# Graph layer with gated update: the joint summing stage with its sums by src put four steps ahead, and the sort's bond loads put ahead of its row loads

## Chip, cores and metric

One Trainium2 chip, one core. The metric is the device time of one execution in microseconds, as the median over several executions. Engines are named TensorE (PE, with PEld for its weight loads), VectorE (DVE), ScalarE (ACT), GpSimd (POOL) and SyncE (SP).

## What is computed

A gated graph layer, a residual and a normalisation, and then a bond message layer, over 12,500 nodes of 128 features and 412,500 edges sorted by `dst`. What the change touches is the two segment sums of the first layer (sums of rows of x over edges, by `dst` and by `src`) and the sorting of edge records by `src` that comes before:

```python
h = feat                                            # x, 12500 x 128
feat_in, feat_out = h @ W_in.T + b_in, h @ W_out.T + b_out
a_in = _seg_mean(feat_in[src], dst, N)              # by dst: gather rows of src
a_out = _seg_mean(feat_out[dst], src, N)            # by src: needs edges in order of src
a = jnp.concatenate((a_in, a_out), axis=1)
h = _gru_cell(a, h, w_ih, w_hh, b_ih, b_hh)
...
x = _layernorm(x + h)
x = _layernorm(x + bond_messages(x, edge_index, edge_attr_64))
```

The kernel sums x itself and applies the weights to the sums.

## The kernel before

The program is a row of stages with a barrier behind each: counts and tables, `sum_in_first`, `sort_records`, `sum_rest`, `node_update`, `messages`, `finish`. The edges are cut into slots of 128, each of which lies in one block of 128 nodes.

`sum_in_first` and `sum_rest` each do half of the sums by `dst`: GpSimd gathers the 128 rows of x of a slot by an indirect DMA, VectorE makes a one-hot matrix of the slot's local node numbers, TensorE multiplies both into a PSUM bank, and VectorE adds the bank to the block's row of `acc`.

`sort_records` writes one record per edge (ids, bond, x of dst, a one) into its place in the order by `src`, in `edges_a` and `edges_b`, with one indirect DMA of GpSimd per slot (L1110). For that SyncE and ScalarE each load four of the eight bonds of a group (`load_bonds`, L913 and L1068), SyncE loads rows of ids that VectorE needs to find the places (`load_rows`, L906), and ScalarE fills the records (L1075, L1078). SyncE's loop (L933 to L942) is one queue in program order.

`sum_rest`, the joint stage, runs 208 steps. A step u has eight gathered slots by `dst` and five windows by `src`: a window is 512 records of `edges_a` or `edges_b`, 4 per partition, loaded by one DMA (L1158). The engines' parts of a step:

- GpSimd (L1244): waits for the step's ids and for TensorE to be done with the gather buffers of four steps before (`s_agg_in`, which starts four steps ahead), then issues eight gathers (L1252). There are 32 gather buffers, four steps.
- SyncE (L1165): loads the five windows of step u once TensorE has summed windows of u-2 (two sets of window buffers), waits until sums by dst of u-3 are made, and loads the ids of step u+5, both planes (the rows to gather, and the local numbers) with one DMA (L1149).
- VectorE, per turn u: `add_in(u)`, eight adds into `acc` (L1211); `add_out(u)`, five adds into `sum_out` (L1220); `prepare_out` for step u+2, which waits for its windows, subtracts (L1196) and compares (L1200), for three and then two windows; `prepare_in` for step u+2 (L1188). The block numbers of both kinds come by one load of 13 values (L1231). The loop body is eight steps.
- TensorE, per turn: `sum_in(u)`, eight matmuls (L1284), and `sum_out(u+1)`, 20 matmuls (L1272).

At the start VectorE zeroes `sum_out` (L1181) and GpSimd waits for that. The semaphores that the change speaks of are `s_hot_in` (one-hot rows by dst made), `s_agg_in` and `s_agg_out` (sums made), `s_g` (one per gather buffer) and `s_win` (windows landed).

Of the kernel before, what the change touches and what calls it, by code (L numbers as in the profile page):

```python
# [5 lines left out]
I32 = mybir.dt.int32  # L6
# [5 lines left out]
P = 128  # L12
# [834 lines left out]
def sort_records(c):  # L847
# [48 lines left out]
    with nc.Block() as block:  # L896
        @block.sync
        def _(sp):
# [31 lines left out]
            for part in range(SPARTS):  # L930
                if part:
                    sp.wait_ge(c.s_copy[part + 1], 16)
                with sp.Fori(part * (TURNS_R // SPARTS), (part + 1) * (TURNS_R // SPARTS)) as i:  # L933
                    for g in range(LOOK):
                        u = i * LOOK + g
                        sp.wait_ge(s_hot, u * 4 + 12)
                        load_rows(u + 2, g % 2)
                        sp.wait_ge(s_sc[2 * (g % GRPS)], i * (2 * QUAD * 16) + g // GRPS * (QUAD * 16))
                        load_bonds(u, 2 * (g % GRPS))
                        if g % GRPS == 2:  # L940
                            sp.wait_ge(s_xv, i * (2 * LONG) + (g // GRPS * 2 * QUADS + XV_0))
                            load_ids(i * 2 + (g // GRPS + 1), (g // GRPS + 1) % 2)  # L942
# [174 lines left out]
def sum_rest(c):  # L1117

    nc = c.nc
    s_zero, s_step, s_go = c.sem("s_zeroed"), c.sem("s_steps"), c.sem("s_go")  # L1120
    s_ids, s_win, s_g = c.sems("s_ids_in", LOOK), c.sems("s_windows_in", 4), c.sems("s_gathered", DEEP)
# [3 lines left out]
    W, AHEAD = D + 1, 5  # L1125
    IN_BANKS, OUT_BANKS = ((0, 3), (3, 6), (6, HALF)), ((0, 3), (3, QPS))
    NI, NO = len(IN_BANKS), len(OUT_BANKS)
    IN_0, OUT_0, ADDED_IN_0, ADDED_OUT_0 = GRPS * NI, 2 * NO, HALF, 2 * QPS
# [13 lines left out]
    ids = [c.small[:, 128 + n * 2 * HALF:128 + (n + 1) * 2 * HALF].rearrange("p (f k) -> p f k", k=HALF) for n in range(LOOK)]  # L1142
    out_bank = [c.bank[0:2], c.bank[2:4]]
    in_bank = c.bank[4:7]
    with nc.Block() as block:
        @block.sync
        def _(sp):
            def load_ids(u, g):
                sp.dma_start(ids[g].rearrange("p f k -> p (f k)"),  # L1149
                             c.slots_d[:, bass.ds(u + B_GROUP, 1), GATHER * HALF:(LOCAL + 1) * HALF]  # L1150
                             .rearrange("p o w -> p (o w)")).then_inc(s_ids[g], 16)
# [12 lines left out]
            for n, edges in enumerate(c.edges):  # L1164
                with sp.Fori(n * (QSTEPS // 2 // LOOK), (n + 1) * (QSTEPS // 2 // LOOK)) as i:  # L1165
                    for g in range(LOOK):
                        u = i * LOOK + g
                        load_windows(u, g % 2, edges)
                        sp.wait_ge(s_agg_in, u * NI + (IN_0 - (LOOK - AHEAD - 1) * NI))
                        load_ids(u + AHEAD, (g + AHEAD) % LOOK)  # L1170
            for k in range(2):
                load_windows(QSTEPS + k, k, c.edges[1])
            for g in range(LOOK):
                sp.wait_ge(s_ids[g], 16 * (QSTEPS // LOOK + (1 if g < AHEAD else 0)))

        @block.vector
        def _(dve):
            step = Chain(dve, s_step)
            nc.vector.memset(near[:, :, D:W], 1.0).then_inc(s_zero, 1)
            nc.vector.memset(far[:, :, D:W], 1.0).then_inc(s_zero, 1)  # L1180
            nc.vector.memset(c.sum_out, 0.0).then_inc(s_zero, 1)  # L1181
            nc.vector.tensor_copy(c.iota_p, c.iota).then_inc(s_zero, 1)
            dve.wait_ge(s_zero, 4)

            def prepare_in(i, g, ahead=0):
                a, b = g % 2 * HALF, (g % 2 + 1) * HALF
                dve.wait_ge(s_ids[g], 16 * i + (16 * ahead + 16))
                nc.vector.tensor_tensor(hot_in[:, a:b, :], ids[g][:, 1, :].unsqueeze(2).to_broadcast([P, HALF, P]),  # L1188
                                        c.iota_p.unsqueeze(1).to_broadcast([P, HALF, P]), ALU.is_equal).then_inc(s_hot_in, 1)

            def prepare_out(i, g, h, ahead=0):
# [3 lines left out]
                dve.wait_ge(s_win[2 * (g % 2) + h], i * (8 * LOOK * (b - a)) + 16 * (b - a) * (LOOK // 2 * ahead + g // 2 + 1))  # L1195
                step.link(nc.vector.tensor_tensor(  # L1196
                    lo.rearrange("p (j k) -> p j k", k=QW), win[:, first + a:first + b, :, 0],
                    c.blk_s[:, bass.ds(i * (LOOK * QPS) + ((g + LOOK * ahead) * QPS + a), b - a)]
# [15 lines left out]
            def add_out(u, g, blocks):  # L1214
                for h, (a, b) in enumerate(OUT_BANKS):
                    dve.wait_ge(s_agg_out, u * NO + (OUT_0 + h + 1))
                    for j in range(a, b):
                        to = c.sum_out[:, bass.ds(blocks[HALF + j], 1), :].rearrange("p o d -> p (o d)")
                        dve.wait_ge(s_acc_out, u * QPS + (ADDED_OUT_0 + j))
                        nc.vector.tensor_tensor(to, out_bank[g % 2][h][:, (j - a) * W:(j - a + 1) * W], to,  # L1220
                                                ALU.add).then_inc(s_acc_out, 1)

            for g in range(2):
                for h in range(NO):
                    prepare_out(0, g, h)
                prepare_in(0, g)
            with dve.Fori(0, QSTEPS // LOOK) as i:
                step.loop(i, LOOK * NO)
                for g in range(LOOK):
                    u, g2, ahead = i * LOOK + g, (g + 2) % LOOK, (g + 2) // LOOK  # L1230
                    blocks = slot_values(c, mybir.EngineType.DVE, S_BLOCKS, u * MIX, HALF + QPS)  # L1231
                    add_in(u, blocks)
                    add_out(u, g, blocks)
                    for h in range(NO):
                        prepare_out(i, g2, h, ahead)
                    prepare_in(i, g2, ahead)
            step.end(QSTEPS // LOOK)
            dve.wait_ge(s_acc_in, HS + ADDED_IN_0)
            dve.wait_ge(s_acc_out, QSTEPS * QPS + ADDED_OUT_0)

        @block.gpsimd
        def _(pool):
            pool.wait_ge(s_zero, 4)
            with pool.Fori(0, QSTEPS // LOOK) as i:  # L1244
                for g in range(LOOK):
                    pool.wait_ge(s_ids[g], 16 * i + 16)
                    for r, (a, b) in enumerate(IN_BANKS):
                        pool.wait_ge(s_agg_in, i * (LOOK * NI) + (NI * g + r + 1))
                        pool.sem_inc(s_go, 1)
                        for k in range(a, b):  # L1250
# [3 lines left out]
                                in_offset=bass.IndirectOffsetOnAxis(ap=ids[g][:, 0, k:k + 1].bitcast(I32), axis=0),  # L1254
# [3 lines left out]
        def _(pe):  # L1258
# [4 lines left out]
            pe.wait_ge(s_zero, 4)  # L1263
# [13 lines left out]
            def sum_in(i, g):  # L1277
                u = i * LOOK + g
                pe.wait_ge(s_hot_in, u + 1)
                for r, (a, b) in enumerate(IN_BANKS):  # L1280
                    pe.wait_ge(s_acc_in, u * HALF + b)
                    for k in range(a, b):
                        pe.wait_ge(s_g[g % GRPS * HALF + k], 16 * (LOOK // GRPS) * i + 16 * (g // GRPS + 1))
                        last = nc.tensor.matmul(in_bank[r][:, (k - a) * W:(k - a + 1) * W], hot_in[:, g % 2 * HALF + k, :],  # L1284
                                                gath[g % GRPS * HALF + k], start=True, stop=True)
                    last.then_inc(s_agg_in, 1)

            sum_out(0, 0)
            with pe.Fori(0, QSTEPS // LOOK) as i:
                for g in range(LOOK):  # L1290
                    sum_in(i, g)
                    sum_out(i * LOOK + (g + 1), (g + 1) % LOOK)
# [862 lines left out]
```

## Time and profile before

| what | us |
|---|---|
| median of 3 runs (lowest to highest) | 13780.42 (13775.32 to 13793.6) |
| the profiled execution's own time | 13790.1 |
| its span, first to last instruction | 13788.4 |

| engine | busy us | share of the span |
|---|---|---|
| GpSimd | 9705.6 | 70% |
| TensorE (matmul) | 8650.6 | 63% |
| VectorE | 8351.6 | 61% |
| ScalarE | 2713.3 | 20% |

The shares are averages over stages with different limits, so a stage has to be looked at by itself. Times in the views are counted from the span's start. A row of a timeline gives start, length, engine, line, operation, and in brackets the idle time before it and what ended that; SPq is an issue by SyncE's queue, L524 the helper that loads values into registers.

### The profile page before, as it was taken

To read this page: it belongs to the slowest core of one execution; us is meant where nothing else is said; L and a number is where in the kernel's file an instruction comes from. 1 tells how busy PE (TensorE), PEld (TensorE's weight loads), DVE (VectorE), ACT (ScalarE), POOL (GpSimd) and SP (SyncE) were. 2 spreads that over 40 slices of the span, in tenths; PEclk is the share of its full clock that TensorE was granted. 3 is DMA by queue.
4 is the path that set the end of the run, shared out by engine and by line. 5 is a ranking of instruction groups with operands and counts; after the bars stand their busy time and mean duration, and the time that the engine had idled before them with its cause. 6 is when DMAs were issued, how large, how long until landed. Compare 5 with 4: busy or idle time off the path is not lost. (4 is left out here: it accounts for less than half of the span.)

```text
span 13788.4 us, 248865 instructions
## 1 busy us (share of the span) xinstructions
PE 8650.6 (63%) x53687; PEld 7661.1 (56%) x53688; DVE 8351.6 (61%) x29389; ACT 2713.3 (20%) x7251; POOL 9705.6 (70%) x10125
## 2 busy tenths in 40 slices
PE   3777776333333333333577777797888888888876
PEld 2555554333333333333577777556777777777775
DVE  6555555666666666666677777554444455444444
ACT  0000000111111111111000000154444444444444
POOL 3777776777777777777777777306777777777774
PEclk9555555555656555666788888898999999999998
DMA  5822223666666666666677777513333334333336
GB/s 178 308 54 54 54 54 84 197 198 196 199 196 199 197 199 196 199 196 199 174 187 186 186 186 186 95 52 76 80 79 79 80 88 94 80 79 80 79 79 82
DMA packets 2665496, 1884.08 MB, mean 137 GB/s; under 512 B 1375795, under 2 KB 2460371, under 8 KB 2664784
## 3 DMA queue, kind: packets, MB, share of 16 engines
q1 hardware_dynamic: 1505269, 806.75, 22.1%
q0 software_dynamic: 377360, 782.89, 19.9%
q10 hardware_dynamic: 782662, 292.60, 8.8%
q14 instruction: 183, 1.49, 0.0%
q8 instruction: 22, 0.36, 0.0%
HBM read 1509.53 MB, written 483.44 MB: 145 GB/s over the span
## 5 line engine op out<-in xcount | busy, mean ns | idle before, releaser
L1846 POOL DMA_INDIRECT p<-q_rows,small x3432 | 3250.1, 947 | 1643.5 <-issue 1000.0
L1051 PE MATMUL bank<-p,ring 128*128 x6656 | 1549.0, 426 | 2714.7 <-DVE ring L972 2711.5
L1051 PEld LDWEIGHTS bank<-p,ring 128*128 128x128 f32 x6656 | 1437.8, 328 | 2826.1 <-issue 2826.1
L1110 POOL DMA_INDIRECT edges_a<-ring,small x1664 | 1635.7, 983 | 563.1 <-issue 441.4
L1110 POOL DMA_INDIRECT edges_b<-ring,small x1664 | 1632.5, 981 | 507.6 <-issue 441.1
L799 POOL DMA_INDIRECT ring<-in_x,ring x1664 | 1573.9, 946 | 533.7 <-issue 530.0
L1884 PE MATMUL bank<-ring 128*128 128x256 f32 x3432 | 1205.4, 437 | 766.4 <-DVE p L1796 766.1
L830 PE MATMUL bank<-ring 128*128 128x129 f32 x3328 | 1240.3, 491 | 617.8 <-DMA ring<-in_x,ring 525.1
L1252 POOL DMA_INDIRECT ring<-in_x,small x1352 | 1278.7, 946 | 463.2 <-issue 411.3
L1272 PE MATMUL bank<-p,ring 128*128 128x129 f32 x8360 | 1194.3, 312 | 525.1 <-DVE ring L1200 525.1
L1272 PEld LDWEIGHTS bank<-p,ring 128*128 128x128 f32 x8360 | 1157.7, 226 | 562.5 <-issue 562.5
L830 PEld LDWEIGHTS bank<-ring 128*128 128x128 f32 x3328 | 834.1, 314 | 975.7 <-DMA ring<-in_x,ring 675.9
L1075 ACT COPY ring<-small 128x16 f32<-128x16 f32 x832 | 175.4, 211 | 5860.8 <-issue 3698.3
L1806 DVE TENSOR_TENSOR acc<-bank,acc 128x129 f32 x3424 | 998.8, 292 | 460.6 <-issue 28.2
L1796 DVE TENSOR_TENSOR p<-bank,p 128x512 f32<-128x512 f32 x858 | 553.0, 686 | 1134.7 <-DMA p<-q_rows,small 1133.4
L1888 PEld LDWEIGHTS bank<-p,ring 128*128 128x128 f32 x6864 | 1169.6, 213 | 125.6
L1888 PE MATMUL bank<-p,ring 128*128 x6864 | 1158.2, 296 | 0.0
L1884 PEld LDWEIGHTS bank<-ring 128*128 128x128 f32 x3432 | 589.1, 215 | 845.9 <-DVE p L1796 845.9
L1938 ACT ACTIVATE p<-p 128x128 f32<-128x128 f32 x3424 | 1047.2, 389 | 54.0 <-DVE p L1796 6.5
L744 DVE TENSOR_TENSOR acc<-bank,acc 128x129 f32 x1664 | 486.5, 292 | 938.1 <-PE bank L830 783.3
L1002 DVE CAST small<-small 128x4 int32<-128x4 f32 x832 | 158.9, 191 | 1385.8 <-DMA edges_a<-ring,small 691.5
L1903 PE MATMUL bank<-p,ring 128*128 128x129 f32 x6848 | 931.6, 283 | 21.5 <-DVE acc L1806 16.2
(289 smaller groups left out, 14195.4 us busy)
## 6 DMA issues: line engine op xcount, KB each, us to landing
p<-rows_by_slot SPq DMA_DIRECT2D x418, 928.0 KB
p<-edges_b SPq DMA_DIRECT2D x530, 262.0 KB
p<-edges_a SPq DMA_DIRECT2D x520, 262.0 KB
bonds_by_dst<-in_bond ACTq DMA_DIRECT2D x5, 20625.0 KB, 159.1
ring<-edges_a ACTq DMA_DIRECT2D x1792, 33.0 KB
p<-q_rows,small POOLq DMA_INDIRECT x3432
ring<-edges_b ACTq DMA_DIRECT2D x1664, 33.0 KB
ring<-bonds_by_dst ACTq DMA_DIRECT2D x1672, 32.0 KB
```

What stands on the lines that cost most here:

```text
L799: pool.indirect_dma_start(out=gath[:, at, 0:D], out_offset=None, in_=c.ins["x"], in_offset=bass.IndirectOffsetOnAxis(ap=ids[g][:, GATHER, ...
L830: last = nc.tensor.matmul(sums[g % 2][r][:, (k - a) * W:(k - a + 1) * W], hot[g % 2][:, k, :], gath[:, at, :], start=True, stop=True)
L1051: last = nc.tensor.matmul(found[q][:, j, :], hot_t[g % GRPS][:, QUAD * h + j, :], x, start=True, stop=True, skip_group_check=True)
L1110: pool.indirect_dma_start(out=c.edges[s], out_offset=bass.IndirectOffsetOnAxis(ap=pos[:, k:k + 1], axis=0), in_=rec[:, k, :], in_offset=No ...
L1252: pool.indirect_dma_start(out=gath[at][:, 0:D], out_offset=None, in_=c.ins["x"], in_offset=bass.IndirectOffsetOnAxis(ap=ids[g][:, 0, k:k + ...
L1272: last = nc.tensor.matmul(out_bank[g % 2][h][:, (j - a) * W:(j - a + 1) * W], hot_out[:, at * QW + k, :], win[:, at, k, 2:2 + W], start=(k ...
L1806: nc.vector.tensor_tensor(dst, sums[r][:, (k - a) * (D + 1):(k - a + 1) * (D + 1)], dst, ALU.add).then_inc(s_acc, 1)
L1846: pool.indirect_dma_start(out=gath[g][:, k, :], out_offset=None, in_=c.q_dram, in_offset=bass.IndirectOffsetOnAxis(ap=gidx[g][:, k:k + 1], ...
L1884: nc.tensor.matmul(x_bank[q][:, r * 2 * D:(r + 1) * 2 * D], bond_t[n][:, pair, :], wide, start=True, stop=False, skip_group_check=True)
L1888: last = nc.tensor.matmul(x_bank[q][:, j * D:(j + 1) * D], hot_t[n][:, QUAD * q + j, :], p, start=False, stop=True, skip_group_check=True)
L1903: last = nc.tensor.matmul(sums[r][:, (k - a) * (D + 1):(k - a + 1) * (D + 1)], onehot[g][:, k, :], msg[g % 2][:, k, :], start=True, stop=T ...
L1938: nc.scalar.activation(msg[n][:, k, 0:D], gath[g][:, k, :], ACT.Relu, scale=msg[n][:, k, D:D + 1]).then_inc(s_msg, 1)
```

## The change

1. In the loop of `sort_records`, SyncE loads the bonds of group u first, and then waits for VectorE and loads the rows of u+2.
2. In `sum_rest` the sums by src run four steps ahead of those by dst (`LEAD`): turn u adds dst sums of u and src sums of u+4, prepares windows of u+6 and one-hot rows by dst of u+2. TensorE does `sum_in(u)` and `sum_out(u+5)`. A prologue does the first four src steps, and the last eight turns are written out.
3. The ids are split: the rows to gather (`ids`, eight buffers) and the local numbers (`local`, four buffers), each with a DMA of its own. SyncE loads, for step v, windows of v, locals of v once `s_hot_in` has reached v, and ids of v+5 once the gathers of v-3 have landed. `s_hot_in` starts at 3.
4. The loops of VectorE and TensorE have four steps instead of eight. VectorE loads its block numbers with two loads, of 8 and of 5 values.
5. `sum_out` is zeroed by ScalarE, and VectorE waits for that ahead of its first add by src. GpSimd waits for ids alone.

```diff
@@ sort_records, SyncE
                         u = i * LOOK + g
+                        sp.wait_ge(s_sc[2 * (g % GRPS)], i * (2 * QUAD * 16) + g // GRPS * (QUAD * 16))
+                        load_bonds(u, 2 * (g % GRPS))
                         sp.wait_ge(s_hot, u * 4 + 12)
                         load_rows(u + 2, g % 2)
-                        sp.wait_ge(s_sc[2 * (g % GRPS)], i * (2 * QUAD * 16) + g // GRPS * (QUAD * 16))
-                        load_bonds(u, 2 * (g % GRPS))
@@ sum_rest, SyncE
+            def load_locals(u, n):
+                sp.dma_start(local[n], c.slots_d[:, bass.ds(u + B_GROUP, 1), LOCAL * HALF:(LOCAL + 1) * HALF]
+                             .rearrange("p o w -> p (o w)")).then_inc(s_loc[n], 16)
...
-                        u = i * LOOK + g
-                        load_windows(u, g % 2, edges)
-                        sp.wait_ge(s_agg_in, u * NI + (IN_0 - (LOOK - AHEAD - 1) * NI))
-                        load_ids(u + AHEAD, (g + AHEAD) % LOOK)
-            for k in range(2):
-                load_windows(QSTEPS + k, k, c.edges[1])
+                        v, last = i * LOOK + g, (g - 3) % GRPS * HALF + HALF - 1
+                        load_windows(v, g % 2, edges)
+                        sp.wait_ge(s_hot_in, v)
+                        load_locals(v, g % TURN_V)
+                        sp.wait_ge(s_g[last], i * (16 * LOOK // GRPS) + 16 * ((g - 3) // GRPS + 1))
+                        load_ids(v + AHEAD, (g + AHEAD) % LOOK)
@@ sum_rest, VectorE
+            dve.sem_inc(s_hot_in, HOT_0)
-            nc.vector.memset(c.sum_out, 0.0).then_inc(s_zero, 1)
...
+            def turn(i, g, most=QSTEPS):
+                u = i * TURN_V + g
+                add_in(u, blocks_in(u))
+                if g + LEAD < most:
+                    add_out(u + LEAD, g, blocks_out(u + LEAD))
+                for h in range(NO):
+                    if g + LEAD + 2 < most:
+                        prepare_out(i, (g + LEAD + 2) % TURN_V, h, (g + LEAD + 2) // TURN_V)
+                if g + 2 < most:
+                    prepare_in(i, (g + 2) % TURN_V, (g + 2) // TURN_V)
...
+            dve.wait_ge(s_blank, 1)
+            for v in range(LEAD):
+                add_out(v, v, blocks_out(v))
+                for h in range(NO):
+                    prepare_out(0, (v + 2) % TURN_V, h, (v + 2) // TURN_V)
+            with dve.Fori(0, TURNS_S - 2) as i:
+                step.loop(i, TURN_V * NO)
+                for g in range(TURN_V):
+                    turn(i, g)
...
@@ sum_rest, ScalarE, GpSimd, TensorE
+            nc.scalar.activation(c.sum_out.rearrange("p b d -> p (b d)"),
+                                 c.ones_f[:, 0:1].to_broadcast([P, (NB + 1) * W]), ACT.Copy, scale=0.0).then_inc(s_blank, 1)
...
-            pool.wait_ge(s_zero, 4)
...
+            for v in range(LEAD + 1):
+                sum_out(v, v)
+            with pe.Fori(0, TURNS_S - 2) as i:
+                for g in range(TURN_V):
                     sum_in(i, g)
-                    sum_out(i * LOOK + (g + 1), (g + 1) % LOOK)
+                    sum_out(i * TURN_V + (g + LEAD + 1), g + LEAD + 1)
```

How this moves instructions, at three places. An ISA row is a wait or a register step.

SyncE in the joint stage, from the last window load of a step to the first of the next; before:

```order
L1158 DMA p<-edges_a 128x4x131
L1169 ISA
L1149 ISA
L1149 DMA small<-dst_slot_ids 128x16
L524 ISA
L524 TENSOR_LOAD tab
L1156 ISA
L1158 ISA
L1158 DMA p<-edges_a 128x4x131
```

and with the change:

```order
L1167 DMA p<-edges_a 128x4x131
L1159 ISA
L1159 DMA small<-dst_slot_ids 128x8
L1180 REGISTER_ALU
L1155 ISA
L1155 DMA small<-dst_slot_ids 128x8
L524 ISA
L524 TENSOR_LOAD tab
L1165 ISA
L1167 ISA
L1167 DMA p<-edges_a 128x4x131
```

There are now two small DMAs with a wait each between two steps' windows: L1159 loads the locals behind the wait for `s_hot_in`, L1155 the ids behind the wait for a gather.

VectorE in a turn of the joint stage, from the last add by dst (into `acc`) to the first add by src (into `p`, which holds `sum_out`); before:

```order
L1211 TENSOR_TENSOR acc<-bank,acc 128x129
L1216 ISA
L1219 ISA
L1220 ISA
L1220 TENSOR_TENSOR p<-bank,p 128x129
```

and with the change:

```order
L1222 TENSOR_TENSOR acc<-bank,acc 128x129
L524 ISA
L524 TENSOR_LOAD tab
L1227 ISA
L1230 ISA
L1231 ISA
L1231 TENSOR_TENSOR p<-bank,p 128x129
```

A second load of block numbers stands between the two kinds of adds.

SyncE in the sort's loop, around the row load (`rows_by_slot`) of its first group; before:

```order
L933 ISA
L906 ISA
L906 DMA p<-rows_by_slot 128x8x232
L938 REGISTER_ALU
L524 ISA
L524 TENSOR_LOAD tab
L913 ISA
L913 DMA ring<-bonds_by_dst 128x64
```

and with the change:

```order
L913 DMA ring<-bonds_by_dst 128x64
L938 ISA
L906 ISA
L906 DMA p<-rows_by_slot 128x8x232
```

The four bond loads (L913) now stand ahead of the row load and of its wait.

## Rows read from the trace of the kernel before

**Rows 1.** Busy time (and count) of PE, PEld, DVE, ACT, POOL; clock, DMA, GB/s; sort, joint.

```profile
2343.00:6661.00 4318.00, 1549.05 (x6656) 1437.81 (x6656) 2868.86 (x15953) 535.39 (x1664) 3268.26 (x3328) 0.59 0.66 197
6661.00:8844.00 2183.00, 1608.94 (x11688) 1554.53 (x11688) 1685.13 (x3758) 0.00 (x0) 1573.85 (x1664) 0.87 0.72 180
```

**Rows 2.** Costliest groups: busy, mean ns, idle before, releaser; the joint stage's gathers.

```profile
L1252 POOL DMA_INDIRECT ring<-in_x,small x1352 | 1278.7, 946 | 463.2 <-issue 411.3 <-PE bank L1284 51.9
```

**Rows 3.** Timeline of VectorE: one turn of the joint stage.

```profile
7535.16 2.04 DVE L1220 TENSOR_TENSOR p<-bank,p 128x129 f32 x5
...
7538.98 0.16 DVE L1196 TENSOR_TENSOR small<-p,blk_s 128x8 f32<-128x8 f32 x1
7539.17 1.22 DVE L1200 TENSOR_TENSOR ring<-small,bank 128x1024 f32<-128x1024 f32 x1
7540.31 1.22 DVE L1188 TENSOR_TENSOR ring<-small,bank 128x1024 f32<-128x1024 f32 x1
7541.44 3.34 DVE L1211 TENSOR_TENSOR acc<-bank,acc 128x129 f32 x8
7544.83 2.04 DVE L1220 TENSOR_TENSOR p<-bank,p 128x129 f32 x5
```

**Rows 4.** Waits from 6661 to 8700: us in total, times, longest.

```profile
DVE acc L1211 <- issue: 78.3, 26, 4.5
```

**Rows 5.** SyncE's timeline in the joint stage, and waits from 6660 to 8840.

```profile
7165.52 3.56 SPq L1158 DMA_DIRECT2D p<-edges_a  x5
7169.37 0.37 SPq L1149 DMA_DIRECT2D small<-dst_slot_ids  x1
...
SPq L1158 <- PE bank L1272: 874.4, 195, 11.7
...
DVE small L1196 <- DMA p<-edges_b: 29.7, 5, 13.0
```

**Rows 6.** Timeline of the joint stage's start.

```profile
6660.90 2.25 SPq L1149 DMA_DIRECT2D small<-dst_slot_ids  x5
...
6663.69 10.70 DVE L1181 MEMSET p<- 128x12771 f32 x1 [2.60 <-issue]
6664.38 3.72 SPq L1158 DMA_DIRECT2D p<-edges_a  x5
...
6674.62 0.17 DVE L1196 TENSOR_TENSOR small<-p,blk_s 128x12 f32<-128x12 f32 x1
...
6675.73 0.98 POOL L1252 DMA_INDIRECT ring<-in_x,small  x1 [23.42 <-issue]
...
6684.54 0.95 POOL L1252 DMA_INDIRECT ring<-in_x,small  x1 [0.31 <-issue]
...
6689.63 0.80 PE L1284 MATMUL bank<-ring 128*128 128x129 f32 x2 [0.62 <-DMA ring<-in_x,small]
```

**Rows 7.** Line L524, the register loads: count, ns shortest/median/longest, 6660 to 8700.

```profile
L524 SPq TENSOR_LOAD <-tab x202: 516/1069/1106, 6663.4 to 8694.6; - x101
L524 DVEq TENSOR_LOAD <-tab x199: 1087/1093/1353, 6681.3 to 8695.3; - x199
```

**Rows 8.** DMA engines: busy tenths of 6664 to 6676; gathers' share over 6660 to 8840.

```profile
DMA  0000006789999999999999740027599999899999
...
q0 software_dynamic: 53248, 109.16, 21.4%
```

**Rows 9.** Timeline of GpSimd near the joint stage's end.

```profile
8753.10 0.94 POOL L1252 DMA_INDIRECT ring<-in_x,small  x1 [26.46 <-PE bank L1284]
```

**Rows 10.** Timeline of the sort's start.

```profile
2353.05 0.68 SPq L926 DMA_DIRECT2D tab<-dst_slot_blocks  x1
...
2362.65 1.89 SPq L913 DMA_DIRECT2D ring<-bonds_by_dst  x4
...
2367.53 0.21 ACT L1075 COPY ring<-small 128x16 f32<-128x16 f32 x1 [2136.33 <-DMA ring<-bonds_by_dst]
...
2369.13 0.99 POOL L1110 DMA_INDIRECT edges_a<-ring,small  x1 [55.82 <-ACT ring L1078]
```

More of the change, by code:

```diff
@@ L1124, in sum_rest @@
                                                 c.sem("s_out_added"))
-    W, AHEAD = D + 1, 5
+    s_blank = c.sem("s_blanked")
+    W, AHEAD, LEAD = D + 1, 5, 4
     IN_BANKS, OUT_BANKS = ((0, 3), (3, 6), (6, HALF)), ((0, 3), (3, QPS))
     NI, NO = len(IN_BANKS), len(OUT_BANKS)
-    IN_0, OUT_0, ADDED_IN_0, ADDED_OUT_0 = GRPS * NI, 2 * NO, HALF, 2 * QPS
+    OUT_0, ADDED_IN_0, ADDED_OUT_0, HOT_0 = 2 * NO, HALF, 2 * QPS, 3
+    IN_0 = GRPS * NI
+    TURNS_S = QSTEPS // TURN_V
+    assert LEAD == TURN_V and TURNS_S * TURN_V == QSTEPS
     NEAR = 26
@@ L1141, in sum_rest @@
     lo_out = c.small[:, 24:24 + QPS * QW]
-    ids = [c.small[:, 128 + n * 2 * HALF:128 + (n + 1) * 2 * HALF].rearrange("p (f k) -> p f k", k=HALF) for n in range(LOOK)]
+    ids = [c.small[:, 128 + n * HALF:128 + (n + 1) * HALF] for n in range(LOOK)]
+    local = [c.small[:, 256 + n * HALF:256 + (n + 1) * HALF] for n in range(TURN_V)]
     out_bank = [c.bank[0:2], c.bank[2:4]]
@@ L1148, in load_ids @@
             def load_ids(u, g):
[L1149 to L1150 removed]
+                sp.dma_start(ids[g], c.slots_d[:, bass.ds(u + B_GROUP, 1), GATHER * HALF:(GATHER + 1) * HALF]
                              .rearrange("p o w -> p (o w)")).then_inc(s_ids[g], 16)
+            def load_locals(u, n):
+                sp.dma_start(local[n], c.slots_d[:, bass.ds(u + B_GROUP, 1), LOCAL * HALF:(LOCAL + 1) * HALF]
+                             .rearrange("p o w -> p (o w)")).then_inc(s_loc[n], 16)
             def load_windows(u, g, edges):
@@ L1225, in _ @@
                     prepare_out(0, g, h)
+            for g in range(2):
                 prepare_in(0, g)
[L1227 to L1237, printed above, removed]
+            dve.wait_ge(s_blank, 1)
[7 more added lines that the diff above has]
+                    turn(i, g)
+            step.end(TURNS_S - 2)
+            for i in range(TURNS_S - 2, TURNS_S):
+                for g in range(TURN_V):
+                    turn(i, g, QSTEPS - i * TURN_V)
             dve.wait_ge(s_acc_in, HS + ADDED_IN_0)
             dve.wait_ge(s_acc_out, QSTEPS * QPS + ADDED_OUT_0)
+        @block.scalar
+        def _(act):
+            nc.scalar.activation(c.sum_out.rearrange("p b d -> p (b d)"),
+                                 c.ones_f[:, 0:1].to_broadcast([P, (NB + 1) * W]), ACT.Copy, scale=0.0).then_inc(s_blank, 1)
+            act.wait_ge(s_blank, 1)
         @block.gpsimd
         def _(pool):
-            pool.wait_ge(s_zero, 4)
             with pool.Fori(0, QSTEPS // LOOK) as i:
@@ L1277, in sum_in @@
             def sum_in(i, g):
-                u = i * LOOK + g
-                pe.wait_ge(s_hot_in, u + 1)
+                u = i * TURN_V + g
+                pe.wait_ge(s_hot_in, u + (HOT_0 + 1))
                 for r, (a, b) in enumerate(IN_BANKS):
```

36 lines of the change are left out of this document (23 added, 13 removed).

## Prediction

> **What bounds the kernel now.** I read the busy time by stage first, then the costliest groups, one turn of the joint stage engine by engine, and last its start and its end. The stages stand one behind the other, with a barrier between, so a stage's change is the kernel's change. The joint stage (`sum_rest`) fills 6661 to 8844, that is 2183 us [rows 1]. GpSimd issues 1664 gathers there [rows 1], at 946 ns each, with 0.30 us of issue between two (411.3 us over 1352, [rows 2]): 1.25 us a gather, 10.0 us a step of eight, 2082 us in all. The reader is to see that this nearly is the stage, and that VectorE stands right behind it: one turn, from the first sum by src to the next, goes from 7535.16 to 7544.83, 9.67 us, without a hole [rows 3], and at each of the 26 loop branches VectorE stands still some 3 us more (78.3 us at 26 places, [rows 4]). Eight turns are so 8 x 9.7 + 3 to 3.6 = 81 us, against 80 of GpSimd: two engines that limit together, with little to gain. SyncE is not late: its window loads wait on TensorE, 195 times (874.4 us in sum), and VectorE waits for them 5 times in 208 steps [rows 5].
>
> **What the change costs, part by part.** Lines are those of the changed kernel where a function is new.
>
> *Start.* The memset of 10.70 us leaves VectorE and GpSimd no longer waits for it: the ids are issued at 6660.90 and the first gather started at 6675.73, behind the memset [rows 6]. With the ids alone it can start some 3 us after their issue, at about 6664: 12 us earlier. ScalarE's zeroing is idle-engine work beside TensorE's first sums; at the memset's own length it ends before the first sum by src is added. If it took twice as long it would still cost no more than those 10 us, once.
>
> *VectorE's turn.* Same adds, same compares. The block numbers are read by two loads instead of one of 13 values, and the second stands between the adds by dst and those by src, where the engine has nothing queued. 13 values take 1093 ns, five on SyncE 516 to 1106 [rows 7]; I take 0.6, and 0.73 with its address. The turn is then 9.7 + 0.73 = 10.4 us. The Trainium skill (Runtime: NRT & Kernel Launch, Instruction fetch mechanics) has about 200 ns per register for such loads, which would make 13 values 2.6 us and five 1.0; the rows show less than half of that for 13, so the measurement decides, and by the page the turn would be 10.9. The loop body halves, from 449 rows of the order to 236, with twice as many branches; the 3 us at a branch may go or stay, between nothing and 52 x 3. In the forecast neither that nor the 0.73 shows, as VectorE waits anyway.
>
> *SyncE's order, which decides.* In the new loop SyncE, with v the step whose windows it loads, does: windows of v; wait for `s_hot_in` >= v; locals of v; wait for the gathers of step v-3; ids of v+5; then windows of v+1. Count the wait. `s_hot_in` starts at 3, so v is reached when the one-hot rows of step v-4 are made (`prepare_in(v-4)`), because the four buffers of the locals are reused. `turn(u)` makes rows for u+2, as its last instruction: v-4 is made at the end of turn v-6. The windows of v+1 are read in the turn with u+6 = v+1, that is turn v-5: the very next one. Windows now lie four steps ahead of the locals that share their queue, so each window load is let go by the last instruction of one turn, and the last instructions of the next turn need it. That is a closed loop, once per turn, and no buffer relaxes it. Its length:
>
> - SyncE from the release to the first window: two small DMAs, each 0.37 us and some 0.3 before it, a load of start values of 1.07 us and some register steps [rows 5, 7]: 2.5 us.
> - Five windows, from the first issue to the last landing. In the quiet start the first is issued at 6664.38 and the DMA engines are busy, in slices of 0.3 us from 6664, from slice 6 to slice 23, which ends at 6671.2: 6.8 us [rows 6, 8], and 0.2 until the semaphore is seen. Gathers take 21.4% of the DMA engines in this stage [rows 8], which stretches the 5.4 us of transfer to 6.9, so 8.5; they run in three quarters of a turn: 7.8. Ends: 7.0 (quiet), and 10.2, at which the first window group was certainly in (6664.38 to 6674.62, no wait, [rows 6]). I take 7.8, nearest to the engines' own slices.
> - VectorE from there: subtract 0.19, compare 1.14, the one-hot rows by dst 1.22 [rows 3] and a tenth for the semaphore: 2.6 us.
>
> Together 2.5 + 7.8 + 2.6 = 12.9 us a turn, against 10.4 of VectorE's own work and 10.0 of GpSimd. VectorE finishes its adds some 6 us into a turn (8 + 5 adds, 5.4 us, and the load) and then waits some 2.5 us for windows; GpSimd, four steps ahead of TensorE at most, is held to the same 12.9. On the second bullet the Trainium skill (DMA: Bandwidth & Descriptors, Anatomy of one DMA) puts most of some 2 us of fixed cost behind the last byte, as the receipt of the write. If all of that came after the slices fall idle, the landing would be near 9.6 instead of 7.8; no row shows it.
>
> *The stage.* Windows of step 6 wait for the gathers of step 2: 6664 + 24 x 1.25 = 6694, and a landing of 4 (a gather issued at 6684.54 reaches TensorE at 6689.63, [rows 6]), then 2 + 7.8 + 2.6: turn 0 ends near 6711, 50 us after the stage's start. Then 201 turns of 12.9 (turn 201 is the last that reads windows): 2593. The last six turns have no windows; GpSimd's last two steps and the adds make some 27. In the last steps the slots are padding (`GATHER` is clamped to the last node, so all gather one row); there the window issues dragged and GpSimd stood for 26.46 us in one piece [rows 9]. Before, VectorE waited for windows only there, 5 times [rows 5]; now each delay counts in full: I add 60 (0 to 100). Sum 50 + 2593 + 27 + 60 = 2730, against 2183: **+547 us**.
>
> *Sort.* SyncE is done with its tables at about 2353.7 but loads the first bonds at 2362.65, behind the rows that wait for VectorE; ScalarE waits for those bonds until 2367.53 and the first scatter starts at 2369.13 [rows 10]. Issued at once they land some 5 us after 2354.5 and the scatter starts near 2360: **-9 us**. After that GpSimd's 3328 scatters set the pace (3268 us busy and an issue gap each, of 4318, [rows 1]) and the swapped order changes none of their waits: rows are loaded two groups ahead, and bonds wait for scatters that the located rows had waited for too.
>
> Sum: +547 - 9 = +538 on the profiled execution, 13790.1 us, so 14328. The median of the runs shown is 13780.42, 9.7 below it: **14320 us**.
>
> **Rivals.**
>
> 1. *VectorE's turn sets the pace, not the window loop.* For it: both engines were even before, and a 0.73 us load lands in a turn with no slack. Then 50 + 201 x 10.4 + 87 = 2227, +44 - 9: about 13815, slower by 0.25%. It decides if the five windows land within 5.3 us of the first issue (10.4 - 2.5 - 2.6). Against it: their issue alone takes 3.56 us [rows 5], and their transfer ran to 6.8 with nothing beside it. Chance 0.05.
> 2. *Faster: the gathers alone set the pace.* One mechanism: sums by src four steps ahead take TensorE's and VectorE's work out of the gathers' way, and the loop stops go (26 x 3). Place: GpSimd's wait for TensorE's bank. Then 6664 + 2082 + 25 for the last step + 40 of padding = 8811, 33 us less, and 9 of the sort: 13738, faster by 0.3%. It decides if a turn is under 10.0 us, so if windows land within 4.9 us and the second load hides. For it speaks that the old stage was at 81 against 80. Against it, the closed loop. That the gathers start earlier holds in any case. Chance 0.05.
> 3. *The windows land later*, as by the receipt above: 9.6 us makes the turn 14.7, 201 x 1.8 = +362: 14680. For it: no row gives the landing itself, only 10.2 as an upper end. Against it: four bond loads are used 4.88 us after the first issue, 1.89 of them issue [rows 10], so nothing near 2 us stands behind a transfer as an extra. Chance 0.04.
>
> **How the numbers follow.** The forecast has 0.86. Within it the turn runs from 12.1 (quiet landing 7.0, -161 us) to 13.7 (+161), most of it inside 12.2 to 13.6, and the padding gives -60 to +40: 14150 to 14480. Rivals 1 to 3 are left outside, 0.14 together, and a few per cent of the forecast's own tail. About 0.2% (28 us) is what a measurement of this kernel tells from no change. Faster: rival 2, 0.05. The same: rival 1's lower edge and mishaps, 0.03. Slower: 0.92.
>
> **What would show it.** In the changed profile: the joint stage some 2730 us long; VectorE idle before the subtract of L1207 some 200 times, 2 to 3 us each and 400 to 600 us together, ended by a DMA of edges_a or edges_b; SyncE's wait at L1159 ended by VectorE's L1199, in place of the wait for TensorE; GpSimd idle for TensorE's bank of L1320, several hundred us; VectorE's stops at the loop branch gone; first scatter near 2360. Window loads issued within 3 us of the end of `prepare_in` would show the loop; issued well before, with VectorE never waiting, they would refute it, and turns of 10.0 to 10.4 us would give the case to rivals 2 or 1.

## The result, and the profile after

| | median us | lowest to highest | ratio to before, 95% interval |
|---|---|---|---|
| before | 13777.87 | 13764.08 to 13793.6 | |
| changed | 14246.15 | 14235.33 to 14253.12 | 1.0339 (1.0321 to 1.0357) |

The change makes the kernel slower by 468 us. The profiled execution of the changed kernel took 14235.33 us, with a span of 14231.9. The joint stage after, as in [rows 1] (busy us and count of PE, PEld, DVE, ACT and POOL, then clock, DMA share, GB/s):

```profile
6638.00:9293.00 2655.00, 1791.17 (x11648) 1750.15 (x11648) 1687.20 (x3747) 10.84 (x1) 1569.73 (x1664) 0.78 0.58 147
```

The joint stage grew from 2183 to 2655 us, +472. VectorE and GpSimd do the same work in it as before; they wait. The joint stage starts 22 us earlier, and the stages behind took 5 us less: 472 - 22 - 5 = 445 against 443.5 between the two spans. (The medians are 468 apart: the profiled run of the changed kernel is the lowest of its four.)

TensorE's granted clock is lower as well, 0.78 on average against 0.87 (from 6700 to 8700 it stands at the lower of its two levels, 1.2 and 2.4 GHz, for 864 us, 495 before), and its matmuls are busy 182 us longer, after longer waits for VectorE's compares (638.5 us from 6700 to 8700, 400.4 before). In the first and the third run below, which open the loop, this clock is 0.85 from 6700 to 8600, where the changed kernel has 0.79 and the kernel before 0.88; so it follows the loop and is not its cause.

One turn of VectorE and the queue of SyncE beside it, as in [rows 3, 5]:

```profile
7899.67 1.22 DVE L1199 TENSOR_TENSOR ring<-small,bank 128x1024 f32<-128x1024 f32 x1
7900.80 0.29 DVE L1222 TENSOR_TENSOR acc<-bank,acc 128x129 f32 x1
7901.24 2.91 DVE L1222 TENSOR_TENSOR acc<-bank,acc 128x129 f32 x7
7905.08 2.03 DVE L1231 TENSOR_TENSOR p<-bank,p 128x129 f32 x5 [0.93 <-issue]
7909.00 0.17 DVE L1207 TENSOR_TENSOR small<-p,blk_s 128x12 f32<-128x12 f32 x1 [1.89 <-DMA p<-edges_a]
7909.21 1.75 DVE L1211 TENSOR_TENSOR ring<-small,bank 128x1536 f32<-128x1536 f32 x1
7910.88 0.17 DVE L1207 TENSOR_TENSOR small<-p,blk_s 128x8 f32<-128x8 f32 x1
7911.08 1.22 DVE L1211 TENSOR_TENSOR ring<-small,bank 128x1024 f32<-128x1024 f32 x1
7912.22 1.22 DVE L1199 TENSOR_TENSOR ring<-small,bank 128x1024 f32<-128x1024 f32 x1
```

```profile
7901.05 0.34 SPq L1159 DMA_DIRECT2D small<-dst_slot_ids  x1
7901.62 0.33 SPq L1155 DMA_DIRECT2D small<-dst_slot_ids  x1
7903.55 3.56 SPq L1167 DMA_DIRECT2D p<-edges_a  x5
7913.60 0.34 SPq L1159 DMA_DIRECT2D small<-dst_slot_ids  x1
```

The loop can be followed by eye. `prepare_in` (L1199) ends at 7900.89, SyncE's load of locals goes out at 7901.05, the ids at 7901.62, the first window at 7903.55. VectorE has made its 13 adds by 7907.1, stands 1.89 us, and goes on at 7909.00 with the first three windows. Its next `prepare_in` ends near 7913.4, and SyncE's next locals follow at 7913.60.

The waits of VectorE, GpSimd and SyncE from 6630 to 9330 (us in all, times, longest):

```profile
POOL ring L1288 <- PE bank L1320: 612.6, 205, 10.0
DVE small L1207 <- DMA p<-edges_b: 229.2, 114, 8.3
DVE small L1207 <- DMA p<-edges_a: 215.1, 107, 8.8
DVE p L1231 <- PE bank L1308: 90.8, 111, 0.9
DVE p L1231 <- issue: 77.9, 95, 1.2
...
SPq L1159 <- DVE ring L1199: 1349.6, 202, 11.8
```

The signs named ahead are there: VectorE waits 444 us for windows, SyncE's wait ends with VectorE's L1199 in 202 steps where it ended with TensorE before [rows 5], GpSimd is held 613 us for TensorE's bank, and the stops at the loop branch [rows 4] are gone. The two rows of L1231 are the second load of block numbers: 168.7 us in 206 places, 0.82 each. The view puts one of them down to TensorE's bank, but both go when the load is moved (second experiment).

The turn is measured on the rows by dst of L1199 (count, ns, first and last start), from turn 0 to the padding:

```profile
L1199 DVE TENSOR_TENSOR ring<-small,bank x191: 1215/1215/1217, 6695.3 to 9099.9; 128x1024 f32<-128x1024 f32 x191
```

(9099.9 - 6695.3) / 190 = **12.66 us a turn**, against 10.15 before (198 rows of L1188 there, from 6696.7 to 8696.3). Averaged over these turns of the trace, SyncE issues the first window 2.51 us behind the end of L1199, VectorE subtracts the first three windows 5.65 us after that issue, and its next L1199 ends 4.49 us after this subtract: 12.65 together.

At the two starts, as in [rows 6, 10], first one more row of the kernel before, the first load of its sort:

```profile
2343.27 0.41 SPq L902 DMA_DIRECT2D small<-dst_slot_ids  x1
```

and then the changed kernel:

```profile
2338.87 0.41 SPq L902 DMA_DIRECT2D small<-dst_slot_ids  x1
...
2358.07 0.98 POOL L1110 DMA_INDIRECT edges_a<-ring,small  x1 [49.06 <-ACT ring L1078]
...
6638.65 2.25 SPq L1155 DMA_DIRECT2D small<-dst_slot_ids  x5
6638.67 10.84 ACT L1274 ACTIVATE p<-ones_f 128x12771 f32<-128x12771 f32 x1 [32.47 <-PEq L2166]
...
6641.26 0.98 POOL L1288 DMA_INDIRECT ring<-in_x,small  x1 [11.11 <-DMA small<-dst_slot_ids]
```

The first scatter is 11 us earlier, but 4 of these lie ahead of the sort, in stages that the change leaves alone: from the sort's first load to the first scatter it is 19.2 us now and was 25.9, so 7 us are the new order's. (The bonds go out at 2351.01, 2362.65 before.) Of the 22 us by which the joint stage starts earlier, the other 11 come among the scatters (4271 us from the first to the last, 4282 before; the ten traces with the new order go from 4271 to 4285). The first gather starts 2.6 us behind its ids, and ScalarE's zeroing lies beside other work. Both parts of the change do what they should; they are small beside the loop.

### The profile page after: what moved, and what is told of

Same layout as the page of the kernel before. It is cut to its first block and busy times, and to the rows that moved or that the text cites. A ratio compares the mean times of both kernels' runs of the same rounds, so it can differ in the third digit from the quotient of the medians.

```text
span 14231.9 us, 249467 instructions
## 1 busy us (share of the span) xinstructions
PE 8829.1 (62%) x53647; PEld 7856.1 (55%) x53648; DVE 8351.0 (59%) x29378; ACT 2722.9 (19%) x7252; POOL 9678.1 (68%) x10125
## 5 line engine op out<-in xcount | busy, mean ns | idle before, releaser
L1051 PEld LDWEIGHTS bank<-p,ring 128*128 128x128 f32 x6656 | 1441.7, 329 | 2805.5 <-issue 2805.4
L1308 PE MATMUL bank<-p,ring 128*128 128x129 f32 x8320 | 1411.4, 349 | 910.8 <-DVE ring L1211 910.8
L1308 PEld LDWEIGHTS bank<-p,ring 128*128 128x128 f32 x8320 | 1372.6, 263 | 949.7 <-issue 923.2
L1930 PEld LDWEIGHTS bank<-p,ring 128*128 128x128 f32 x6864 | 1158.9, 212 | 122.9
L1945 PE MATMUL bank<-p,ring 128*128 128x129 f32 x6848 | 934.8, 284 | 20.8 <-DVE acc L1848 17.3
```

The source lines that it names most:

```text
L1051: last = nc.tensor.matmul(found[q][:, j, :], hot_t[g % GRPS][:, QUAD * h + j, :], x, start=True, stop=True, skip_group_check=True)
L1308: last = nc.tensor.matmul(out_bank[g % 2][h][:, (j - a) * W:(j - a + 1) * W], hot_out[:, at * QW + k, :], win[:, at, k, 2:2 + W], start=(k ...
L1930: last = nc.tensor.matmul(x_bank[q][:, j * D:(j + 1) * D], hot_t[n][:, QUAD * q + j, :], p, start=False, stop=True, skip_group_check=True)
L1945: last = nc.tensor.matmul(sums[r][:, (k - a) * (D + 1):(k - a + 1) * (D + 1)], onehot[g][:, k, :], msg[g % 2][:, k, :], start=True, stop=T ...
```

## The experiments

The theory: the window loads of step v+1 are let go by the last instruction of one turn and needed in the next, and this loop is the 12.66 us. The rivals: the windows are late for another reason (TensorE's release, the wait for gathers, the transfer).

**Locals two steps behind the windows.** SyncE's wait for `s_hot_in` is then for a step made two turns earlier (`HOT_0` is 6; the first two loads are of no use and the last two stand behind the loop; the diff is cut to SyncE's loop, and VectorE's counts for the locals follow it):

```diff
-                        sp.wait_ge(s_hot_in, v)
-                        load_locals(v, g % TURN_V)
+                        sp.wait_ge(s_hot_in, v + 1)
+                        if g in (4, 5):
+                            sp.wait_ge(s_loc[(g - 2) % TURN_V], 32 * i + 16)
+                        load_locals(v - 2, (g - 2) % TURN_V)
```

> The changed kernel, but SyncE loads the locals of step v-2, not v, behind the windows of step v; so its wait is for the one-hot rows of step v-6, made two turns earlier. Everything else stays. Theory A (the closed loop through the wait for the one-hot rows sets the turn of 12.65 us): the loop opens, VectorE's own work sets the turn, 9.7 + 0.8 for the second load = 10.5 us; 201 turns less 2.15 us each are 432, so about 13815 us (13780 to 13850), VectorE idle for windows only in the last steps, GpSimd still held by TensorE's bank. Theory B (the windows come late for another reason: the wait for gathers, TensorE's release of the buffers, or the transfer among the gathers): no or little change, 14100 to 14250.

Measured: 13830.24 us, ratio 1.0031 (1.0019 to 1.0042). The rows by dst, and the waits at windows and at the adds by src from 6700 to 8700:

```profile
L1204 DVE TENSOR_TENSOR ring<-small,bank x198: 1212/1215/1217, 6725.4 to 8793.7; 128x1024 f32<-128x1024 f32 x198
```

```profile
DVE p L1236 <- PE bank L1313: 87.2, 106, 0.9
DVE p L1236 <- issue: 69.6, 83, 1.2
...
DVE small L1212 <- DMA p<-edges_a: 3.0, 3, 1.5
```

The turn is (8793.7 - 6725.4) / 197 = 10.50 us, the waits for windows are 3.0 us in all, and the second load's stop stands as it did. One wait of SyncE held 416 us; theory B falls.

**Both loads of block numbers at the turn's start**, on top of the run before:

```diff
-                add_in(u, blocks_in(u))
+                near_b = blocks_in(u)
+                far_b = blocks_out(u + LEAD) if g + LEAD < most else None
+                add_in(u, near_b)
                 if g + LEAD < most:
-                    add_out(u + LEAD, g, blocks_out(u + LEAD))
+                    add_out(u + LEAD, g, far_b)
```

> As the run before with locals of step v-2, and the block numbers of both kinds of adds are loaded at the turn's start, where VectorE has two compares queued. Theory A: with the loop open and the second load covered the turn falls to VectorE's 9.7 or GpSimd's 10.0 us, whichever is longer, so 10.0 to 10.1: about 13815 - 206 x 0.45 = 13720 (13700 to 13760). If the load's stop of 0.8 us is not covered there, or if VectorE was not what bound the run before, no difference from it; Theory B again 14100 to 14250.

Measured: 13727.52 us, ratio 0.9956 (0.9939 to 0.9972): 0.4% faster than the kernel before. The turn and the stops that are left at the adds by src:

```profile
L1204 DVE TENSOR_TENSOR ring<-small,bank x199: 1212/1215/1218, 6724.0 to 8700.6; 128x1024 f32<-128x1024 f32 x199
```

```profile
POOL ring L1295 <- PE bank L1327: 52.5, 128, 13.8
...
DVE p L1236 <- issue: 0.2, 1, 0.2
```

(8700.6 - 6724.0) / 198 = 9.98 us: GpSimd's eight gathers of 1.25. The load is covered by the two compares that are queued there.

**Rows by dst ahead of the compares by src** (`prepare_in` ahead of `prepare_out`), with SyncE as in the change:

```diff
+                if g + 2 < most:
+                    prepare_in(i, (g + 2) % TURN_V, (g + 2) // TURN_V)
                 for h in range(NO):
                     if g + LEAD + 2 < most:
                         prepare_out(i, (g + LEAD + 2) % TURN_V, h, (g + LEAD + 2) // TURN_V)
-                if g + 2 < most:
-                    prepare_in(i, (g + 2) % TURN_V, (g + 2) // TURN_V)
```

> The changed kernel with one move: in VectorE's turn the one-hot rows by dst (prepare_in) are made ahead of the two prepare_out, not behind them. SyncE is as in the change, its wait for step v-4 too. Theory A (release by the last instruction of a turn, needed by the last ones of the next): the release comes 3.1 us earlier in the turn and the first windows are then due a whole VectorE turn of 10.4 later, against 2.5 + 5.5 to the first bank and 7.4 to the second: the wait goes, the turn is VectorE's own 10.5 us, about 13815 us (13780 to 13860). Theory B (the locals' wait is not what holds the windows): within 30 us of the changed kernel's 14246.

Measured: 13852.83 us, ratio 1.0044 (1.0027 to 1.0061). SyncE's wait from 6700 to 8700 is still ended by the rows by dst,

```profile
SPq L1159 <- DVE ring L1199: 852.8, 189, 8.0
```

and VectorE waits for windows twice, 2.7 us. So it is not the wait as such: the place of the releasing instruction in the turn decides. The same wait, released some 3.2 us earlier in the turn (7909.00 to 7912.22 in the turn shown above), costs almost nothing.

**Ids ahead of the wait**: in SyncE's loop the wait for gathers and the load of ids stand ahead of the wait for `s_hot_in` and the locals.

> The changed kernel with SyncE's two small loads in the other order: first the wait for gathers and the ids of step v+5, then the wait for the one-hot rows and the locals. Theory A: the ids' 0.57 us (from one small issue to the next in the trace) leave the loop, everything else in it stays: 202 x 0.57 = 115 us less, 14130 us (14110 to 14170), and the first window 2.0 us behind the release. Theory C (the wait for gathers is what holds SyncE): the two waits end at the same time, no change, 14246. Theory B: no change either.

Measured: 14173.84 us, ratio 1.028 (1.0263 to 1.0298), so 72 us less than the changed kernel. SyncE's window loads of a step, and VectorE's release and use around them:

```profile
7913.87 3.57 SPq L1167 DMA_DIRECT2D p<-edges_b  x5
```

```profile
7910.64 1.21 DVE L1199 TENSOR_TENSOR ring<-small,bank 128x1024 f32<-128x1024 f32 x1
...
7919.80 0.17 DVE L1207 TENSOR_TENSOR small<-p,blk_s 128x12 f32<-128x12 f32 x1 [1.86 <-DMA p<-edges_b]
```

The first window goes out 2.02 us behind the end of the rows by dst (7911.85), as expected, but VectorE uses the first three at 7919.80, 5.93 us later, where it was 5.45 in the turn of the changed kernel above. Averaged over the turns of each trace, the first issue comes 0.56 us sooner (1.95 against 2.51) and the first subtract 0.20 later behind it (5.85 against 5.65). So part of the gain is given back there; why the landing is longer was not found out. Sign and place are the theory's, the size 72 of 115.

**Half rows gathered**, to see how far the gathers stretch the window transfers: `in_` is x seen as rows of 64, `out` the first 64 columns, and the kernel leaves out the other half of each row.

> The changed kernel, but each gather fetches half a row (256 bytes in place of 512, and of a wrong row, so the sums by dst are of other numbers; the other columns are left as they lie); the count of gathers, the waits and the order are the same. Theory (the windows' landing is stretched by the gathers that share the DMA engines: 5.4 us of own transfer at a gathers' share of 15.6% in the changed kernel's steady state, where the prediction took 21.4%): with a share near half of that the transfer shrinks by 0.4 to 0.5 us a turn, so the turn goes to about 12.2 us and the time to about 14150 us (14140 to 14200). Rival (the landing of 7.4 us is the windows' own issue and transfer, gathers don't matter, or their packets count and not their bytes): turn 12.65, within 20 us of 14246.

Measured: 14234.22 us, ratio 1.0322 (1.0304 to 1.0339), against 1.0339 of the change: no difference that the intervals allow to tell. From 6660 to 9280 the gathers' queue took this share of the DMA engines, where it was 17.5% with whole rows:

```profile
q0 software_dynamic: 52961, 54.34, 12.5%
```

The interval's lower end, 1.0304, is 14210 us, so the 14150 of the theory is out. But that figure took a share near half, and the share fell by less than a third. For 17.5 to 12.5% the prediction's stretch gives 5.4 / 0.825 - 5.4 / 0.875 = 0.37 us a turn, or 0.28 in three quarters of it: 56 to 75 us, 14171 to 14190, which is out too. For the first three windows alone it would be three fifths of that, 34 to 45 us, at the interval's edge; there the averages over the turns decide, and they say the same: 12.60 against 12.66 us a turn, with the first subtract 5.62 against 5.65 behind the first issue. The rival stands: near a third less of the share bought 12 us in the medians. Whether the count of packets, which is unchanged, would matter was not tried.

**Groups of two and three windows**: `OUT_BANKS` is `((0, 2), (2, QPS))` in place of `((0, 3), (3, QPS))`.

> The changed kernel with the five windows of a step taken as a group of two and then one of three, in place of three and then two. In the changed kernel VectorE stood 419 us ahead of the first group's subtract and only 12 ahead of the second's, so there the first three windows' landing (5.45 us after the first issue in the turn read) closes the loop, not the last two's. With two first, the first group is due one issue (0.75 us) sooner, at about 4.8, and its subtract and compare take 1.4. Theory D (the last window lands 7.0 to 7.8 us after the first issue, as the prediction had it, and was covered by the first group's compare): the second group is now waited for each turn, the turn is 2.5 + 7.4 + subtract, compare of three and the rows by dst 3.1 + 0.1 = 13.1 us, so about 14335 us (14260 to 14420), with VectorE's idle time ahead of the second group's subtract near 200 us. Rival (all five are in within 6.3 us, the prediction's landing was far too long): the turn is 2.5 + 4.8 + 4.4 = 11.8 us, about 14080 us.

Measured: 14414.75 us, ratio 1.0456 (1.0437 to 1.0475), at the upper end of theory D. VectorE's idle time before the subtracts by their size from 6690 to 9100 (12 columns: three windows; 8: two), first of the changed kernel, then of this run, and then SyncE's window loads of one step of this run and VectorE's use of the last of them:

```profile
L1207 DVE TENSOR_TENSOR small<-p,blk_s 128x12 f32<-128x12 f32 x191 | 33.4, 175 | 383.2 <-DMA p<-edges_a 198.2 <-DMA p<-edges_b 185.0
L1207 DVE TENSOR_TENSOR small<-p,blk_s 128x8 f32<-128x8 f32 x191 | 31.8, 166 | 4.8 <-DMA p<-edges_b 1.3 <-DMA p<-edges_a 1.0
```

```profile
L1207 DVE TENSOR_TENSOR small<-p,blk_s 128x12 f32<-128x12 f32 x179 | 31.5, 176 | 322.0 <-DMA p<-edges_a 175.0 <-DMA p<-edges_b 147.1
L1207 DVE TENSOR_TENSOR small<-p,blk_s 128x8 f32<-128x8 f32 x179 | 30.2, 169 | 184.1 <-DMA p<-edges_a 100.2 <-DMA p<-edges_b 83.9
```

```profile
7904.90 3.57 SPq L1167 DMA_DIRECT2D p<-edges_a  x5
```

```profile
7912.71 0.17 DVE L1207 TENSOR_TENSOR small<-p,blk_s 128x12 f32<-128x12 f32 x1 [2.23 <-DMA p<-edges_a]
```

Now both groups are waited for, the second 322 us in all and not 200, and the last window is used 7.81 us after the first issue (7904.90 to 7912.71; on average over the turns 7.88). This is theory D: the landing of all five is near the 7.8 that the prediction had. With 2.51 ahead of it and 3.10 behind, the turn is 13.49 us on average. In the changed kernel the last two are used 7.59 us after the first issue on average, almost without a wait (4.8 us in all): there only the first three are waited for, and the compare of these (1.75) covers the rest.

**The sort's swap alone**, on the kernel before.

> The kernel before with nothing of the change but the sort's bonds ahead of its rows. Theory: the first scatter starts as early as in the changed kernel, 11 us ahead (2358.07 against 2369.13 in the two traces), and GpSimd's scatters then run at the same pace, so the sort ends 11 us sooner and the kernel is at -11 us (-5 to -20), under 0.2%. Rival: the rows, now loaded behind the wait for scatters and four bond issues, come late to the locating engine and the gain is given back in the sort: 0, or some us slower, with more idle time of GpSimd in the sort than before.

Measured: 13768.14 us against 13787.6, ratio 0.9984 (0.9975 to 0.9993). The first scatter starts at 2357.75, 11 us earlier, of which 4.7 lie ahead of the sort (its first load is issued at 2338.57). So the start shows 7 us, and the interval goes from 10 to 34: some gain comes after the start. From the first to the last scatter this run takes 4275 us; the two traces with the old order have 4282 and 4290, the ten with the new one 4271 to 4285. Where that part comes from is not shown. The rival falls: nothing is given back.

**The start alone**: zeroing on ScalarE and GpSimd waiting for ids only, on the kernel before.

> The kernel before with nothing of the change but the zeroing on ScalarE and GpSimd waiting for ids only. Theory: the first gather starts 12 us earlier, but VectorE's first windows land some 3 us before its memset ended and its second pair of compares ends as before, near 22 us after the stage's start; so the first add starts 6 to 7 us earlier and the kernel is at -6 us (0 to -12), within 0.2%. Rival: the steady state decides alone (two engines at 81 and 80 us per eight steps) and the gathers' head start is used up: 0.

Measured: 13790.71 us, ratio 1.0001 (0.9992 to 1.001). The first add starts 20.4 us after the stage's first instruction of VectorE (6666.04 to 6686.45), 22.7 before (6661.00 to 6683.71), but the stage's length stays: 2184 (6666.04 to 8850.23) against 2183. The interval, -11 to +14 us, doesn't tell the theory's -6 from 0, but the trace speaks for the rival: of the 6 to 7 us that the theory expected at the first add 2.3 are there, and they are used up on the way to the stage's end.

**Loop of eight steps** on the run with locals two steps behind: `turn` is written twice in a loop of half as many rounds.

> The run with locals of step v-2 (13830 us), where VectorE's own turn of 10.5 us sets the pace, with VectorE's loop of four steps written as a loop of eight (25 branches instead of 50). Theory: the stop of some 3 us at each branch of the kernel before comes with the long loop body, so it is back at 25 branches: +75 us, 13905, and VectorE shows some 25 stops before its first add. Rival: the stop is not the loop's length but the 13-value load or the place of the load, which are unchanged here: no stop, 13830.

Measured: 13901.82 us, ratio 1.0081 (1.0067 to 1.0095), 72 us over the loop of four. From 6700 to 8700:

```profile
DVE acc L1227 <- issue: 59.8, 22, 3.4
```

The stops of [rows 4] are back with the long loop body, and with nothing else changed. The four-step loop is a true gain of the change, once VectorE sets the pace.

**No wait for gathers** on the run with both loads early: ids go one step ahead, behind TensorE's sums of step v-7.

> The run with locals of step v-2 and both loads of block numbers at the turn's start (13727.5 us), with one wait more removed: ids are loaded one step ahead instead of five, so SyncE waits there for TensorE's sums of step v-7 instead of the gathers of step v-3. Theory: in that run SyncE stood 743 us at the gathers' wait and VectorE 38 us for windows in 80 places, and GpSimd 56 us for TensorE's bank; these go and GpSimd's 208 x 10.0 us remain: 13690 to 13715. Rival: the 38 us lie in VectorE's slack against GpSimd and GpSimd's waits are of the start and the padding: no change, 13727.

Measured: 13714.48 us, ratio 0.9946 (0.9932 to 0.9959). The waits for windows are one of 2.5 us, and GpSimd's for TensorE's bank 37 us. Against the 0.9956 (0.9939 to 0.9972) without this step the intervals overlap, so its own worth is open; its median is the lowest of all the runs.

## Why the prediction was right, point by point

- *The closed loop.* Right, and shown three ways: opened by the distance of the locals, by the place of the release in the turn, and shortened by the ids. Without it the changed kernel comes to 13830 and 13853 us, beside the 13815 of rival 1; with the second load covered to 13727.5, beside the 13738 of rival 2. Both rivals were the next walls behind the loop, and priced within 40 us.
- *"2.5 + 7.8 + 2.6 = 12.9 us a turn."* Measured 12.66. On average over the turns the first window is issued 2.51 us behind the release, the last two windows are subtracted 7.59 behind that issue, and the turn ends 2.55 later. The first and the last term stand. **The step that is off is the middle one: the landing of five windows is 7.59 or less here, not 7.8, and the last of the five doesn't close the loop.** The third does: VectorE waits 383 us ahead of the first subtract and 5 ahead of the second. In the turn above it is 2.66 to the first issue, 5.45 to the first subtract, and 4.44 from there to the end of the rows by dst (7913.44), 12.55 together. The last two windows land while VectorE compares the first three. The sum was 0.24 a turn too long by it, 201 x 0.24 = 48 us.
- *How 7.8 was come by.* It doesn't follow from its own working: three quarters of the way from 7.0 to 8.5 is 8.1, which makes 13.2 a turn and 60 us more (still in the range). And *the stretch by the gathers* under it, 5.4 to 6.9 at 21.4% of the engines, is not borne out: halved rows bought 12 us in the medians where this stretch would have given 56 to 75 (34 to 45 for the first three windows). So that 7.8 came out near 7.59, and near the 7.88 of the run with two and three, was in part luck. Why the landing is above the 7.0 of the quiet start stays open.
- *The receipt* (rival 3). The last window is used 7.59 us after the first issue on average, 7.88 where it is waited for, not 9.6. The Trainium skill's rule on the receipt (DMA: Bandwidth & Descriptors, Anatomy of one DMA), a section on the DMAs that GpSimd issues, would, put on top of the idle slices, have given that 9.6; the trace, of loads by SyncE, doesn't agree with adding it there. The prediction's own argument against this rival was weaker than it reads: 4.88 - 1.89 leaves 3.0 us behind the last bond issue, which is room for 2.
- *The stage's sum* of 2730 against 2655. Turn 0 ends at 6696.5, 58 us after the stage's start, not 50. 201 turns at 12.66 are 2544, not 2593. The padding cost 20, not 60: turn 201 ends at 9260.8, 2564 after turn 0. The last turns took 32, not 27. So +8 - 49 - 40 + 5 = -76 against the -75 found. The ends of turn 201 and of the stage, in VectorE's timeline:

```profile
9259.60 1.22 DVE L1199 TENSOR_TENSOR ring<-small,bank 128x1024 f32<-128x1024 f32 x1
...
9291.16 0.73 DVE L1222 TENSOR_TENSOR acc<-bank,acc 128x129 f32 x2 [0.21 <-DVE acc L1222]
```

- *The second load*, 0.73: 0.82 measured. It cost 103 us between the runs with locals behind the windows (13830.24 to 13727.52), once GpSimd's 10.0 us are the floor.
- *The sort*, -9, all of it at the start: 7 there in the trace, 19 (10 to 34) by itself. So the start was sized 2 us too high, and the scatters, which it put at no change, may hold the rest of the gain. *The start* of the joint stage: 12 us earlier as said, and worth nothing, which the forecast did not depend on.

## What to carry to other kernels

When loads of two kinds share a queue and one kind is moved ahead, find for each wait in that queue which instruction ends it and at which place of its loop it stands, then count the turns until the load behind it is needed: a wait that is harmless one turn earlier becomes the pace of the stage. Such a loop is loosened by moving the releasing instruction or the distance of the load, not by work that lies outside it (here halved gathers bought 12 us). And when a gain is locked behind such a wait, the next walls (here VectorE's turn, then the gathers) can be priced from the old trace before the lock is taken off.

## What was not expected of the hardware

- Register loads of eight and of five values take the same time. VectorE's loads in the changed kernel from 6660 to 9000, two of each turn, of eight and five values:

```profile
L524 DVEq TENSOR_LOAD <-tab x370: 585/602/617, 6665.2 to 8997.7; - x185
```

  Thirteen values took 1093 ns [rows 7]. So the time doesn't follow the count; what it follows, these rows don't tell. The Trainium skill's 200 ns per register (Runtime: NRT & Kernel Launch, Instruction fetch mechanics) agrees with neither 5, 8 nor 13.
- The stop at a loop branch (3 us) belongs to the long body: none at 50 branches of four steps, 22 of 2.7 us on average with eight. The DMA packets of kind `instruction` from 6700 to 8700 (packets, MB, share of the engines), in the run with the loop of eight and in the run of four that it was made from, which differs from it in VectorE's loop alone:

```profile
q14 instruction: 140, 1.15, 0.2%
```

```profile
q14 instruction: 6, 0.05, 0.0%
```

  The kernel before has 125 there, the changed one 4. So in the long body some six such packets come in each round, with the short one hardly any, and each of the 22 stops has such a packet in it or within 1 us before it. The same section of the Trainium skill says that a branch whose target isn't in the fetched window has to wait for it; the trace agrees. The bound lies between the two lengths, and no run shows where.
